# Expert weights spread over the partitions by broadcasting DMAs instead of matmuls

**Profiler page.** How to read it: one execution, slowest core, us unless ns; L and a number is a source line. 1 busy time by engine, 2 the same in 40 slices (tenths; PEclk the granted TensorE clock), 3 DMA queues, 4 the chain that set the end, 5 groups by cost and what they waited for, 6 DMA issues and landing times.

```text
span 1234.9 us, 21323 instructions
## 1 busy us (share of the span) xinstructions
PE 1116.6 (90%) x5987; PEld 916.6 (74%) x5987; DVE 969.8 (79%) x1945; ACT 691.0 (56%) x1109; POOL 695.5 (56%) x550
## 2 busy tenths in 40 slices
PE   2366999999899989999999998999989999999997
PEld 2355878778687877878778787877778787787875
DVE  6546787887878788787788878798887979878776
ACT  3123656565565656556565654666556565656564
POOL 4015484655648465574756546475654747566684
PEclk9978999999999999999899998999999999999999
DMA  8463533515053351706336170442506244240000
GB/s 200 54 60 35 62 34 50 54 24 81 3 68 37 51 55 20 81 4 70 37 42 62 17 87 3 59 45 39 67 9 72 26 58 46 37 50 10 1 10 9
DMA packets 132955, 56.42 MB, mean 46 GB/s; under 512 B 86224, under 2 KB 131664, under 8 KB 132816
## 3 DMA queue, kind: packets, MB, share of 16 engines
q1 hardware_dynamic: 132432, 54.23, 36.2%
q0 software_dynamic: 384, 0.53, 0.4%
HBM read 12.78 MB, written 4.19 MB: 14 GB/s over the span
## 4 chain that ended last, share of the span: by engine, by line
issue 32%; POOL 26%; PE 25%; DVE 8%; SPq 5%; DMA 1%; ACT 1%; POOLq 1%; DVEq 0%; ACTq 0%
POOL h_lo L489 10%; POOL acc L479 8%; POOL expert_p L469 6%; PE p_m L951 5%; SPq L327 4%; PE p_s L933 3%; PE p_u L843 2%; PE p_u L845 2%; PE p_u L844 2%; PE p_y L843 2%; PE p_y L845 2%; PE p_y L844 2%; POOL rstd L445 2%; DVE xn L639 2%; PE p_s L917 1%
## 5 line engine op out<-in xcount | busy, mean ns | idle before, releaser
L489 POOL TENSOR_TENSOR h_lo<-h_full,h_hi 128x512 fp32r<-128x512 f32 x256 | 342.6, 1344 | 333.2 <-DVE h_hi L817 314.2
L567 ACT ACTIVATE h_full<-p_u 128x512 f32<-128x512 f32 x512 | 306.9, 599 | 354.3 <-PE p_u L845 343.6
L820 DVE TENSOR_TENSOR h_lo<-h_full,h_hi 128x512 fp32r<-128x512 f32 x256 | 243.3, 956 | 46.5 <-ACT h_hi L572 41.8
L843 PE MATMUL p_u<-x_hi,up_hi 128*128 128x512 f32 x512 | 218.5, 427 | 9.4 <-issue 9.4
L843 PE MATMUL p_y<-h_hi,dn_hi 128*128 128x512 f32 x512 | 206.5, 403 | 10.2 <-DVE h_lo L820 9.2
L845 PE MATMUL p_u<-x_hi,up_lo 128*128 128x512 f32 x512 | 203.3, 397 | 0.0
L844 PE MATMUL p_u<-x_lo,up_hi 128*128 128x512 f32 x512 | 202.7, 396 | 0.0
L845 PE MATMUL p_y<-h_hi,dn_lo 128*128 128x512 f32 x512 | 202.4, 395 | 0.0
L844 PE MATMUL p_y<-h_lo,dn_hi 128*128 128x512 f32 x512 | 201.6, 394 | 0.0
L817 DVE CAST h_hi<-h_full 128x512 fp32r<-128x512 f32 x272 | 129.8, 482 | 26.9 <-ACT h_full L567 24.8
L572 ACT ACTIVATE h_hi<-p_u 128x512 fp32r<-128x512 f32 x240 | 142.5, 594 | 0.0
(11 more groups left out here) (131 smaller groups left out, 1620.3 us busy)
## 6 DMA issues: line engine op xcount, KB each, us to landing
k_rows<-k_hi SPq DMA_DIRECT2D x128, 64.0 KB
k_rows<-k_lo SPq DMA_DIRECT2D x128, 64.0 KB
q_rows<-q_hi SPq DMA_DIRECT2D x124, 64.0 KB
q_rows<-q_lo SPq DMA_DIRECT2D x124, 64.0 KB
c_in<-in_ctx_dram SPq DMA_DIRECT2D x16, 256.0 KB, 8.8
x_in<-in_x_dram SPq DMA_DIRECT2D x16, 256.0 KB, 9.2
v_rows<-v_sb SPq DMA_DIRECT2D x64, 64.0 KB, 5.1
out_dram<-c_in SPq DMA_DIRECT2D x16, 256.0 KB, 7.8
```

Of the source, the lines that this page charges most:

```text
L489: nc.gpsimd.tensor_tensor(h_lo[:, slot % NH, :], h_full[:, slot % NH, :], f32(h_hi[:, slot % NH, :]), ALU.subtract).then_inc(h_lo_pool, 1)
L567: nc.scalar.activation(h_full[:, slot % NH, :], p_u[:, slot % 2, :], ACT.Gelu_apprx_tanh).then_inc(h_full_ready, 1)
L820: nc.vector.tensor_tensor(h_lo[:, slot % NH, :], h_full[:, slot % NH, :], f32(h_hi[:, slot % NH, :]), ALU.subtract).then_inc(h_lo_dve, 1)
L843: nc.tensor.matmul(out, lhs_hi, rhs_hi, start=start, stop=False)
```

**Starting point.**

| what | value |
|---|---|
| time, median of 3 runs (lowest to highest) | 1233.53 us (1233.4 to 1236.88) |
| the profiled execution: its own time, and its span | 1236.63 us, 1234.9 us |
| TensorE (PE) busy over the span | 1116.6 us, 90% |
| VectorE (DVE) busy | 969.8 us, 79% |
| ScalarE (ACT) busy | 691.0 us, 56% |
| GpSimd (POOL) busy | 695.5 us, 56% |
| 0 to 110 us: PE, DVE busy; granted clock; DMA share | 48.6 us, 58.9 us; 0.88; 0.63 |
| 110 to 530 us: the same | 400.2 us, 343.9 us; 1.00; 0.40 |
| 530 to 950 us: the same | 398.8 us, 339.2 us; 0.98; 0.37 |
| 950 to 1170 us: the same | 212.3 us, 180.1 us; 1.00; 0.30 |
| 128 copies of ScalarE to wb | median 588 ns |
| 128 weightings of VectorE (prod) | median 681 ns |
| bytes moved by the hardware DMA queue | 54.23 MB in 132,432 packets |

**Reference program.**

```
x = x + xattn(layernorm(x), ctx)          # relu projections q, k, v; softmax(q k / sqrt(8)) v
y = layernorm(x)
w = softmax(y @ router_w)                 # [token, 8]
w = top4(w) / sum(top4(w))                # zero for the other 4 experts
for e in range(8):                        # the kernel computes all 8 and weighs them
    out += w[:, e] * (gelu(y @ up_w[e]) @ down_w[e])
x = x + out
```

**Modification.** The weight rows wT are no longer rounded, split or multiplied by pick. They are stored to a scratch tensor in device memory, and each expert's row is read back by a DMA that broadcasts it to 128 partitions; experts 0 and 1 are issued from SyncE, experts 2 to 7 from ScalarE. wb has two buffers. The weighting of an expert moves from slot 4e + 7 to slot 4e + 9 (two slots later), GpSimd's addition with it, and TensorE's first down product of an expert waits for the weighting of the expert two before it. Semaphores, the set-up of pick and renumbered waits are left out below.

```diff
-        pick = sb("pick", [P, E, P], F32R)
-        wT = sb("wT", [P, TOK], F32R)
+        wT = sb("wT", [E, TOK])
+        w_dram = nc.dram_tensor("w_dram", [2, E, TOK], F32).ap()
-        wb = sb("wb", [P, TOK])
+        wb = sb("wb", [P, 2, TOK])
...
 # SyncE
+            def spread_weight(g, odd, e):
+                if begun(g):
+                    sp.wait_ge(prod_ready, E * g + e - 1)
+                sp.dma_start(wb[:, e % 2, :], w_dram[odd, e:e + 1, :].broadcast_to([P, TOK])).then_inc(wb_loaded[e % 2], 16)
             def experts(g, odd, slot):
+                if slot == W_TURN + 2:
+                    sp.wait_ge(wT_ready, g + 1)
+                    sp.dma_start(w_dram[odd], wT[:]).then_inc(w_stored, 16)
+                    sp.wait_ge(w_stored, 16 * (g + 1))
+                    spread_weight(g, odd, 0)
+                    spread_weight(g, odd, 1)
...
 # GpSimd
-                if slot in (0, CH) and begun(g):
+                if slot in (2, CH + 2) and begun(g):
                     add(g - 1, E - 2 + slot // CH)
-                if slot % CH == 0 and slot // CH >= 3:
+                if slot % CH == 2 and slot // CH >= 3:
                     add(g, slot // CH - 2)
...
 # ScalarE
-            def spread_weight(g, e):
-                act.wait_ge(wb_made, E * g + e + 1)
-                if e or begun(g):
-                    act.wait_ge(prod_ready, E * g + e)
-                nc.scalar.copy(wb[:], p_y[:, (e + 1) % 2, :]).then_inc(wb_ready, 1)
+            def spread_weight(g, odd, e):
+                act.wait_ge(prod_ready, E * g + e - 1)
+                act.dma_start(wb[:, e % 2, :], w_dram[odd, e:e + 1, :].broadcast_to([P, TOK])).then_inc(wb_loaded[e % 2], 16)
             def experts(g, odd, slot):
-                if slot % CH == 2:
-                    if slot > CH:
-                        spread_weight(g, slot // CH - 1)
-                    elif begun(g):
-                        spread_weight(g - 1, E - 1)
+                if slot % CH == 3 and slot // CH >= 2:
+                    spread_weight(g, odd, slot // CH)
...
 # VectorE
-                    nc.vector.tensor_copy(w_round[:], w_norm[:]).then_inc(round_done, 1)
-                    dve.wait_ge(round_done, g + 1)
-                    nc.vector.tensor_copy(w_split[:, :, 0, :], f32(w_round[:]))
-                    nc.vector.tensor_tensor(w_split[:, :, 1, :], w_norm[:], f32(w_round[:]), ALU.subtract).then_inc(weights_ready, 1)
...
-                dve.wait_ge(wb_ready, E * g + e + 1)
+                dve.wait_ge(wb_loaded[e % 2], 16 * (E // 2 * g + e // 2 + 1))
...
-                if slot % CH == 3:
-                    if slot > CH:
-                        weigh(g, slot // CH - 1)
+                if slot % CH == 1:
+                    if slot > 2 * CH:
+                        weigh(g, slot // CH - 2)
                     elif not first:
-                        weigh(g - 1, E - 1)
+                        weigh(g - 1, E - 2 + slot // CH)
...
 # TensorE
-                if c == 0 and (e or begun(g)):
-                    pe.wait_ge(wb_ready, E * g + e)
+                if c == 0 and (e >= 2 or begun(g)):
+                    pe.wait_ge(prod_ready, E * g + e - 1)
...
-            def spread_weight(g, e):
-                if e == 0:
-                    pe.wait_ge(wT_ready, g + 1)
-                if e or begun(g):
-                    pe.wait_ge(prod_ready, E * g + e)
-                nc.tensor.matmul(p_y[:, (e + 1) % 2, :], pick[:, e, :], wT[:], start=True, stop=True).then_inc(wb_made, 1)
...
-                if c == 1:
-                    if e:
-                        spread_weight(g, e - 1)
-                    elif not first:
-                        spread_weight(g - 1, E - 1)
```

More of the change, by code:

```diff
@@ L153, in build @@
         w_norm = sb("w_norm", [P, PAIRS, E])
-        w_round = sb("w_round", [P, PAIRS, E], F32R)
-        w_split = sb("w_split", [P, PAIRS, 2, E])
         h_full = sb("h_full", [P, NH, TOK])
@@ L192, in build @@
         w_split_done = sem("w_split_done")
-        pick_ready = sem("pick_ready")
         var_ready = [sem(f"var_ready_{k}") for k in (1, 2)]
@@ L233, in build @@
         wT_turned = sem("wT_turned")
-        round_done = sem("round_done")
         compared = sem("compared")
         wT_ready = sem("wT_ready")
-        wb_made = sem("wb_made")
-        wb_ready = sem("wb_ready")
+        w_stored = sem("w_stored")
+        wb_loaded = [sem(f"wb_loaded_{k}") for k in (0, 1)]
         up_done = sem("up_done")
@@ L258, in raw_weights @@
             return probs[:].rearrange("p r h k -> p (r h k)")
-        def raw_pick():
-            return h_full[:, 2:4, :].rearrange("p a m -> p (a m)")
         def raw_down():
@@ L418, in _ @@
         def _(pool):
-            sel = raw_pick().rearrange("p (e m) -> p e m", e=E)
             nc.gpsimd.memset(ident[:], 0.0).then_inc(pool_const, 1)
             nc.gpsimd.memset(earlier[:], 1.0).then_inc(pool_const, 1)
-            nc.gpsimd.memset(sel, 0.0).then_inc(pool_const, 1)
             nc.gpsimd.memset(minus_half[:], -0.5)
             nc.gpsimd.memset(e_base[:], E_BASE).then_inc(pool_const, 1)
-            pool.wait_ge(pool_const, 4)
+            pool.wait_ge(pool_const, 3)
             nc.gpsimd.affine_select(out=ident[:], in_=ident[:], compare_op=ALU.not_equal, fill=1.0, base=0,
@@ L431, in _ @@
                                     pattern=[[1, E], [-1, E]], channel_multiplier=0).then_inc(pool_const, 1)
[L433 to L437, removed]
             nc.gpsimd.memset(f32(k_rows[:]), 0.0).then_inc(k_zeroed, 1)
@@ L543, in back @@
                     nc.scalar.copy(x2_hi[:, odd, :], p_t[:]).then_inc(x2_hi_ready, 1)
-            def spread_weight(g, e):
-                act.wait_ge(wb_made, E * g + e + 1)
-                if e or begun(g):
-                    act.wait_ge(prod_ready, E * g + e)
-                nc.scalar.copy(wb[:], p_y[:, (e + 1) % 2, :]).then_inc(wb_ready, 1)
-            def experts(g, odd, slot):
-                if slot % CH == 2:
-                    if slot > CH:
-                        spread_weight(g, slot // CH - 1)
-                    elif begun(g):
-                        spread_weight(g - 1, E - 1)
+            def spread_weight(g, odd, e):
+                act.wait_ge(prod_ready, E * g + e - 1)
+                act.dma_start(wb[:, e % 2, :], w_dram[odd, e:e + 1, :].broadcast_to([P, TOK])).then_inc(wb_loaded[e % 2], 16)
+            def experts(g, odd, slot):
+                if slot % CH == 3 and slot // CH >= 2:
+                    spread_weight(g, odd, slot // CH)
                 if slot == W_TURN + 1:
+                    if begun(g):
+                        act.wait_ge(w_stored, 16 * g)
                     act.wait_ge(wT_turned, g + 1)
-                    nc.scalar.copy(wT[0:2 * E, :], p_m[0:2 * E, :]).then_inc(wT_ready, 1)
+                    nc.scalar.copy(wT[:], p_m[0:E, :]).then_inc(wT_ready, 1)
                 act.wait_ge(up_done, U * g + slot + 1)
@@ L574, in drain @@
             def drain(g):
-                spread_weight(g - 1, E - 1)
+                pass
             by_group(act, front, back, experts, drain)
@@ L613, in split_weights @@
                         nc.vector.memset(v_rows[SEQ * hp:SEQ * (hp + 1), r, :, hp, DH * T:], 1.0).then_inc(v_zeroed, 1)
[L614 to L619, removed]
+                dve.wait_ge(zeroed, 1)
             def moments(g, k, src):
@@ L744, in back @@
                     nc.vector.tensor_reduce(logit_max[:], logits[:], AX.X, ALU.max).then_inc(route_step, 1)
-                    dve.wait_ge(route_step, 6 * g + 1)
+                    dve.wait_ge(route_step, 5 * g + 1)
                     nc.vector.tensor_tensor(logits[:], logits[:], logit_max[:].unsqueeze(2).broadcast_to([P, PAIRS, E]),
@@ L766, in back @@
                     dve.wait_ge(powers, PAIRS * (g + 1))
-                    dve.wait_ge(route_step, 6 * g + 2)
+                    dve.wait_ge(route_step, 5 * g + 2)
                     nc.vector.scalar_tensor_tensor(out=w_sel[:].rearrange("p r e -> p (r e)"), in0=rank[:].rearrange("p r e -> p (r e)"),
@@ L771, in back @@
                                                    op0=ALU.is_lt, op1=ALU.mult).then_inc(route_step, 1)
-                    dve.wait_ge(route_step, 6 * g + 3)
+                    dve.wait_ge(route_step, 5 * g + 3)
                     nc.vector.tensor_reduce(w_sum[:], w_sel[:], AX.X, ALU.add).then_inc(route_step, 1)
-                    dve.wait_ge(route_step, 6 * g + 4)
+                    dve.wait_ge(route_step, 5 * g + 4)
                     nc.vector.reciprocal(w_inv[:], w_sum[:]).then_inc(route_step, 1)
-                    dve.wait_ge(route_step, 6 * g + 5)
+                    dve.wait_ge(route_step, 5 * g + 5)
                     nc.vector.tensor_tensor(w_norm[:], w_sel[:], w_inv[:].unsqueeze(2).broadcast_to([P, PAIRS, E]),
-                                            ALU.mult).then_inc(route_step, 1)
```

(18 more changed lines are left out.)

**Predicted.** TensorE was taken to bound the steady stretch, busy 400.2 of 420 us. From 1233.5 us, 22 off for matmuls, 21 on for the new wait and 6 off for VectorE gave 1226, with some absorbed 1224 us, range 1203 to 1248.

**Outcome.** Change in run time: +5.1%.

The change made the kernel slower: 1297.12 us (1294.94 to 1302.43, 6 runs) against 1236.47 us before (1233.4 to 1243.27, 6 runs). The ratio is 1.051, 95% interval 1.0472 to 1.0547. The profiled execution took 1295.05 us, its span is 1293.0 us.

The account below looks back on a forecast made before the run.

Parts of the forecast that it names:

- The removed matmuls: Spreading matmuls on TensorE, eight a group: 0.23 us each, 29.4 us gross over 128, less 7.4 us that only lengthens waits: 22 us.
- A new stand of 1.3 us in slot 15: Fourth expert's first down product waits for the second expert's bank, behind attention pair 0's division: 21 us over 16 groups.
- The other experts' banks have slack: Banks of experts other than the second seemed to have slack, so no term was added for their later weightings.
- the sum: Whole kernel: 1233.5 - 22 + 21 - 6 = 1226 us, before some of the new stall is absorbed.
- VectorE's relief: VectorE, relieved just before the new wait and elsewhere, was expected to give back 0.3 to 0.5 us a group, 6 us.
- some of the stand is absorbed: Part of the new TensorE stall would be absorbed, taking the sum of 1226 us to a likeliest 1224 us.
- The broadcasts come early enough: Broadcasts start six slots, over 10 us, before use, so no wait for them was expected.
- the rival: Broadcasts share DMA engines with q and k moves, q_rows late, 1.5 us more a group: about 1248 us; slower overall 0.24.

**Why the prediction was wrong.**

Forecast were 1224 us and, with a chance of 0.58, a faster kernel; it took 1297.1 us, 5.1% slower. The main cause: the weightings, and the additions behind them, taken two slots later. With both put back into their old slots, and the broadcasts kept, the kernel took 1224.5 us, 72.6 us less than the changed kernel and 1.0% less than before. Leaving the broadcasts out (a constant in their place) and keeping the late slots gave 1296.1 us.

The parts come out by moving single weightings:

| part | measured |
|---|---|
| broadcasts instead of matmuls, old slots | 1235.9 to 1224.5 us, -11 us |
| expert 1 late (slot 13, behind a division) | 1224.5 to 1255.2 us, +31 us; taken away from the changed kernel, -32 us |
| expert 7's weighting and addition late (slots 5 and 6, before and beside the normalisation) | 1265.1 to 1244.7 us, -20 us when taken away |
| the six others late; the slots at the loop's jump lost as much | 1244.7 against 1224.5 us, 20 us |

Which of the six does it, and whether by its weighting or its addition, no run separates.

- *The removed matmuls are worth 0.23 us each, 22 us net of those that only lengthen a wait.* The price was right where the matmul stood on the path: slots 1, 5, 21, 25 and 29 each lost 0.23 us, slots 13 and 17 only 0.12 us. The net was put too high: the spreading by DMA alone brought 11 us. In that kernel, with the old slots, TensorE's waits for VectorE's probs (attention probabilities) rose from 5.6 to 14.3 us and those for h_lo (low parts of the gelu) from 9.2 to 13.6 us, and the median slots 0, 3, 6, 14 and 22 are each 0.1 to 0.2 us longer than before.
- *A new stand of 1.3 us in slot 15 of each group, since the bank of expert 1 is freed only behind the division, 21 us.* The mechanism was right, and so was the stand: TensorE's own wait was 18.7 us in 16, and by the medians slots 14 and 15 together went from 9.64 to 10.93 us, 1.3 us a group. Left out was the clock: in 7 groups slot 15 ran at half clock and took 6.9 to 7.2 us instead of 5.5 us, 10 us in all. Together that is about the 31 us. ScalarE waits for the same weighting before it may issue a broadcast, and its gelu comes 1.6 us late; no wait of TensorE names it. The granted clock falls at the other long places too. Between the fill and the last microseconds, 20 stretches at the lower of the two levels, 81.9 us in all, lie in the changed kernel, 2 of 13.7 us before. At half speed that is at most (81.9 - 13.7) / 2 = 34 us of the whole loss, and it is contained in the parts of the table.
- *The other experts' banks have slack.* This is the step that failed. The banks had slack: with expert 1's weighting alone put back, TensorE waited 0.5 us in all for a weighting. But the sum put the seven other late weightings at nothing, and they cost 40 us. A weighting also costs what stands behind it in VectorE's program, and an addition what runs beside it: expert 7's lie before and beside the four operations of slot 5 that write xn, the normalised rows, for which TensorE waits. Their mean went from 751 to 956 ns, from 3.0 to 4.0 us for the four of a group, and TensorE's waits for xn from 35.0 to 50.1 us. The prediction read only the wait that the diff writes, not the order of VectorE's program around each of the eight moved weightings.
- *VectorE's relief gives 6 us back and some of the stand is absorbed.* No such gain came out: the stand kept its 1.3 us a group. Slots 14 and 22 are 0.2 and 0.3 us shorter by the median, but slots 23 and 24 together 0.7 us longer.
- *The broadcasts come early enough, and contention is the strongest way to slower.* The first half holds, the rival doesn't: the wait for q_rows was 29.5 us against 28.9 us, both of the fill, and VectorE never waited for a broadcast in the changed kernel. The Trainium skill, "SBUF — State Buffer", section on the two separate sides, says that engine ports and DMA ports of SBUF don't contend; the 1296.1 us without broadcasts against 1297.1 us agree. That is of the ports, not of the DMA engines, which the rival was about: there the kernel with the old slots carried 72 GB/s, 43 GB/s before, and was 1.0% faster than before.

Of the about 71 us between the sum of 1226 us and the 1297 us measured, the seven other weightings are 40, the clock of slot 15 is 10, the smaller net gain 11 and the missing relief 6; the kernel before was itself 3 us slower in the later runs.

The loop's jump was not in the sum. TensorE's row of it, before and then after:

```profile
602.08 0.49 PE L843 MATMUL p_u<-x_hi,up_hi 128*128 128x512 f32 x1 [1.80 <-issue]
```

```profile
786.21 0.79 PE L824 MATMUL p_u<-x_hi,up_hi 128*128 128x512 f32 x1 [3.59 <-issue]
```

TensorE stands 1.8 us there before and 3.6 us after, and the products behind it run at half clock (durations of 0.63 instead of 0.40 us). All kernels with the six others late show it and both with old slots don't (2.9 us in slot 31), with broadcasts or without, so it comes with the late slots.

What TensorE waits for at the jump is its instructions. In all 40 jumps of the eight traces, a packet of 16 KB on an instruction queue lands 1.75 to 1.95 us before TensorE goes on. In the kernel before it starts 0.5 to 0.8 us behind the start of the group's last up product and takes 0.9 to 1.0 us; in the changed kernel it starts 1.8 to 2.1 us behind it and takes 1.6 to 1.9 us (1.2 to 1.4 us without broadcasts, so they cost about 0.4 us there). The Trainium skill, "Runtime: NRT & Kernel Launch", section "Instruction fetch mechanics", says that a taken branch out of the loaded pages waits for a DMA of the target page; these packets agree. Why the packet starts later is open. GpSimd, whose program now has an addition in slot 30, itself jumps 0.9 us behind the start of that up product, before 2.9 us ahead of it; whether this delays the packet no run tests. The end of that addition is not what releases TensorE: without broadcasts TensorE goes on 0.4 to 0.6 us before it.

**What to carry to other kernels.**

When an operation is moved in a program that runs in order, read the engine's timeline at the new place: what ends before it, what then comes later, and what another engine runs beside it, once for each of the moved copies, and not only at the wait that the diff names. Here TensorE was busy 95% of the time, and a stand of 1.2 us in each group was paid in full and half as much again in clock. Replace the work and keep its slots first; here that half of the change was a gain of 1.0% and the other half cost 5.9%.

**What the hardware showed.**

- The granted clock fell again and again between its two levels (2.4 and 1.2 GHz) with stands of TensorE of only 1.2 to 3.8 us that recur in each group: between 116 and 1170 us its mean was 0.96 in the changed kernel and 1.00 with the old slots, with 961 and 991 of 1054 us busy. The Trainium skill, "TensorE: Matmul & The Clock Gate", section "HAM oscillation — how this bites in real kernels", tells of a kernel in which a wait for a DMA of about 3 to 5 us pushes the clock down at each pass of the loop. This trace agrees that it recurs, with 20 falls against none; here shorter stands were enough: with expert 1's weighting alone late, 4 of 6 falls came in slot 15, in or just behind a stand of 1.2 us.
- Four VectorE tensor_scalar operations of 128x128 f32 took 1.1 us with GpSimd idle, 3.0 us beside two operations of GpSimd and 4.0 us beside three: each one of GpSimd, itself 1.3 us long, cost VectorE about 1 us. The Trainium skill, "SBUF — State Buffer", section on the two separate sides, says that VectorE, in a mode that uses two ports, and GpSimd take a shared pair of ports by turns, for a whole instruction; this agrees.
- A DMA's place in the issuing engine's program can cost more than its transfer: the 256 KB broadcasts landed in 3.4 us (median) in the changed kernel, but issued behind the 16 q moves of SyncE one took 8.2 us to land and left VectorE waiting as long, and the kernel took 1394 us.
